# Joint attention in a new order: PSUM pairs by TensorE's steps, a narrow variance, rstd through memory

## The edit

The list of uses that deals out the PSUM pairs is now sorted by TensorE's own places. All five engines get new places, from a new entry "joint" of the table of places. On TensorE queries and second keys, the halves of the values and the turned halves change their order, and the variance moves from behind the queries to behind the scores. In all but the last two turns the variance is four matmuls into 32 partitions each, 64 columns wide; Ln and Exp work on 64 columns; SyncE stores the 256 numbers to DRAM (keep) and loads them back to all 128 partitions (wide), and `close` waits for that load.

```diff
@@ -201,6 +201,13 @@
             "kc": -5.22, "vc": -4.04, "qc": 5.02, "exp0": 11.71, "T0c": 14.71, "exp1": 14.74, "T1c": 15.62,
             "T2c": 15.74, "z": 20.48, "sq": 28.06, "ln": 30.80, "kbd": 10.17, "vz": 23.38, "keep": 41.04,
             "wide": 41.96}),
+    "joint": (16.6, {
+            "keep": 91.27, "wide": 110.15, "n0": 35.16, "n1": 40.20, "S0": 14.05, "S1": 14.98, "q": 8.68, "k1": -0.21,
+            "k2": 6.05, "V0": 12.26, "V1": 12.21, "T0": 30.29, "T1": 29.39, "heads": 32.31, "project_out": 37.89,
+            "variance": 48.25, "k1c": -1.44, "k2c": 6.42, "act_copy_values": 6.48, "e0": 14.17, "e1": 18.96,
+            "act_copy_turned": 27.53, "copy_heads": 29.20, "square": 40.91, "log_var": 45.02, "rstd": 53.46,
+            "m0": 13.13, "copy_queries": 11.30, "dve_copy_values": 11.38, "m1": 16.74, "s0": 13.68, "s1": 18.80,
+            "z0": 24.07, "z1": 24.35, "dve_copy_turned": 29.01, "residual": 44.24, "close": 74.92}),
 }
 
 
@@ -2534,6 +2541,9 @@
     CT, NB, HP, DJ = 256, 4, 4, 64
     INNER = 2 * HP * DJ
     NT = T // CT
+    BAND = CT // 4
+    PERIOD, place = PLACES["joint"]
+    rows_of = nc.dram_tensor("L3_xattn_rstd", (2, CT), F32, kind="Internal").ap()
     with ExitStack() as ctx:
         s = Scope(nc, ctx, "L3_xattn")
         wq, wk1, wk2, wv1, wv2, wo = (early.tile[n] for n in ("wq", "wk1", "wk2", "wv1", "wv2", "wo"))
@@ -2544,6 +2554,7 @@
         mx, z, rz = s.sbs("mx", [P, 2, 8]), s.sbs("z", [P, 2, 8]), s.sbs("rz", [P, 2, 8])
         On = s.sbs("On", [P, HP, CT])
         r, sq, rs = s.sbs("r", [P, CT]), s.sbs("sq", [P, CT]), s.sbs("rs", [P, CT])
+        bands = s.sbs("bands", [P, BAND])
         ps = ctx.enter_context(nc.psum_tensor("L3_xattn_ps", [P, 8, BANK], F32))
         wo_sum, wo_ready, bo_mm, bo_ready = (s.sem(x) for x in ("wo_sum", "wo_ready", "bo_mm", "bo_ready"))
         q_mm, k1_mm, k2_mm, v0_mm, v1_mm, o_mm, y_mm, var_mm = (s.sem(x) for x in (
@@ -2554,6 +2565,7 @@
             "s_mm", "max_ready", "sub_ready", "exp_ready", "sum_ready", "rz_ready", "norm_ready", "t_mm", "pt_ready"))
         r_ready, sq_ready, ln_ready, rs_ready, closed = (s.sem(x) for x in (
             "r_ready", "sq_ready", "ln_ready", "rs_ready", "closed"))
+        kept, wide_ready = s.sems("kept"), s.sems("wide_ready")
         block = ctx.enter_context(nc.Block())
         xres, cres, ident, cols = k["x"], k["ctx"], k["ident"], k["cols"]
         b_out = cols[:, col["L3_xattn_bo"]:col["L3_xattn_bo"] + 1]
@@ -2562,14 +2574,8 @@
 
         emptied = {"S0": sub_ready[0], "S1": sub_ready[1], "q": q_ready, "k1": k1_ready, "k2": k2_ready,
                    "V0": v0_ready, "V1": v1_ready, "T0": pt_ready[0], "T1": pt_ready[1], "O": on_ready}
-        uses = []
-        for t in range(-1, NT):
-            if t >= 0:
-                uses += [("S0", t), ("S1", t)]
-            if t + 1 < NT:
-                uses += [(n, t + 1) for n in ("q", "k1", "k2", "V0", "V1")]
-            if t >= 0:
-                uses += [("T0", t), ("T1", t), ("O", t)]
+        filled_at = {use: place["heads" if use == "O" else use] for use in emptied}
+        uses = [(use, t) for _, use, t in sorted((t * PERIOD + filled_at[use], use, t) for use in emptied for t in range(NT))]
         turn_of = {use: n for n, use in enumerate(uses)}
 
         def pair(name, t):
@@ -2586,6 +2592,28 @@
 
         def flat(banks):
             return banks.rearrange("p a c -> p (a c)")
+
+        def narrow(t):
+            return t < NT - 2
+
+        @block.sync
+        def _(sp):
+            def keep_rows(t):
+                if narrow(t):
+                    sp.wait_ge(rs_ready, t + 1)
+                    if t >= 2:
+                        sp.wait_ge(wide_ready[t % 2], 16 * (t // 2))
+                    sp.dma_start(rows_of[t % 2:t % 2 + 1, :].rearrange("o (j c) -> (o j) c", j=4), bands[t % 2][0:P:32, :]) \
+                        .then_inc(kept[t % 2], 16)
+
+            def spread_rows(t):
+                if narrow(t):
+                    sp.wait_ge(kept[t % 2], 16 * (t // 2 + 1))
+                    if t >= 2:
+                        sp.wait_ge(closed, t - 1)
+                    sp.dma_start(rs[t % 2][:], rows_of[t % 2:t % 2 + 1, :].to_broadcast([P, CT])).then_inc(wide_ready[t % 2], 16)
+
+            staggered(NT, PERIOD, (place["keep"], keep_rows), (place["wide"], spread_rows))
 
         @block.gpsimd
         def _(pool):
@@ -2598,7 +2626,7 @@
                                        ALU.mult).then_inc(norm_ready[j], 1)
                 return step
 
-            staggered(NT, 16.6, (26.8, normalise(0)), (40.8, normalise(1)))
+            staggered(NT, PERIOD, (place["n0"], normalise(0)), (place["n1"], normalise(1)))
 
         @block.tensor
         def _(pe):
@@ -2686,16 +2714,21 @@
 
             def variance(t):
                 pe.wait_ge(sq_ready, t + 1)
-                pe.matmul(ps[:, 6 + t % 2, CT:2 * CT], k["avg"][:], sq[t % 2][:], start=True, stop=True) \
-                    .then_inc(var_mm, 1)
+                if narrow(t):
+                    for j in range(4):
+                        v = pe.matmul(ps[32 * j:32 * j + 32, 6 + t % 2, CT:CT + BAND], k["avg"][:, 0:32],
+                                      sq[t % 2][:, j * BAND:(j + 1) * BAND], start=True, stop=True)
+                else:
+                    v = pe.matmul(ps[:, 6 + t % 2, CT:2 * CT], k["avg"][:], sq[t % 2][:], start=True, stop=True)
+                v.then_inc(var_mm, 1)
 
             early.wait(pe)
             pe.matmul(ps[:, 7, 0:2], k["center"][:], cols[:, col["L3_xattn_bo"]:col["L3_xattn_bo"] + 2],
                       start=True, stop=True).then_inc(bo_mm, 1)
-            staggered(NT, 16.6, (13.5, scores(0)), (14.9, scores(1)), (4.2, project("q", wq, xres, q_mm)),
-                      (0.0, project("k1", wk1, xres, k1_mm)), (5.1, project("k2", wk2, cres, k2_mm)),
-                      (9.4, values(0, v0_mm)), (11.9, values(1, v1_mm)), (29.3, turn(0)),
-                      (29.8, turn(1)), (32.3, heads), (33.3, project_out), (37.4, variance))
+            staggered(NT, PERIOD, (place["S0"], scores(0)), (place["S1"], scores(1)), (place["q"], project("q", wq, xres, q_mm)),
+                      (place["k1"], project("k1", wk1, xres, k1_mm)), (place["k2"], project("k2", wk2, cres, k2_mm)),
+                      (place["V0"], values(0, v0_mm)), (place["V1"], values(1, v1_mm)), (place["T0"], turn(0)),
+                      (place["T1"], turn(1)), (place["heads"], heads), (place["project_out"], project_out), (place["variance"], variance))
 
         @block.scalar
         def _(act):
@@ -2744,18 +2777,23 @@
 
             def log_var(t):
                 act.wait_ge(var_mm, t + 1)
-                if t >= 2:
+                if narrow(t):
+                    if t >= 2:
+                        act.wait_ge(kept[t % 2], 16 * (t // 2))
+                    act.activation(bands[t % 2][:], ps[:, 6 + t % 2, CT:CT + BAND], ACT.Ln, bias=k["eps5"]).then_inc(ln_ready, 1)
+                else:
                     act.wait_ge(closed, t - 1)
-                act.activation(rs[t % 2][:], ps[:, 6 + t % 2, CT:2 * CT], ACT.Ln, bias=k["eps5"]).then_inc(ln_ready, 1)
+                    act.activation(rs[t % 2][:], ps[:, 6 + t % 2, CT:2 * CT], ACT.Ln, bias=k["eps5"]).then_inc(ln_ready, 1)
 
             def rstd(t):
                 act.wait_ge(ln_ready, t + 1)
-                act.activation(rs[t % 2][:], rs[t % 2][:], ACT.Exp, scale=-0.5).then_inc(rs_ready, 1)
-
-            staggered(NT, 16.6, (0.2, copy_keys("k1", 0, k1_mm, k1_ready)),
-                      (5.9, copy_keys("k2", 1, k2_mm, k2_ready)), (7.4, copy_values),
-                      (11.0, exponent(0)), (16.7, exponent(1)), (25.5, copy_turned),
-                      (27.8, copy_heads), (35.5, square), (37.6, log_var), (38.3, rstd))
+                part = bands[t % 2][:] if narrow(t) else rs[t % 2][:]
+                act.activation(part, part, ACT.Exp, scale=-0.5).then_inc(rs_ready, 1)
+
+            staggered(NT, PERIOD, (place["k1c"], copy_keys("k1", 0, k1_mm, k1_ready)),
+                      (place["k2c"], copy_keys("k2", 1, k2_mm, k2_ready)), (place["act_copy_values"], copy_values),
+                      (place["e0"], exponent(0)), (place["e1"], exponent(1)), (place["act_copy_turned"], copy_turned),
+                      (place["copy_heads"], copy_heads), (place["square"], square), (place["log_var"], log_var), (place["rstd"], rstd))
 
         @block.vector
         def _(dve):
@@ -2832,14 +2870,17 @@
                     .then_inc(r_ready, 1)
 
             def close(t):
-                dve.wait_ge(rs_ready, t + 1)
+                if narrow(t):
+                    dve.wait_ge(wide_ready[t % 2], 16 * (t // 2 + 1))
+                else:
+                    dve.wait_ge(rs_ready, t + 1)
                 dve.wait_ge(v1_mm, t + 1)
                 dve.tensor_tensor(x_of(t), r[t % 2][:], rs[t % 2][:], ALU.mult).then_inc(closed, 1)
 
```

(8 more changed lines are left out.)

## What the kernel has to compute

```python
def _L3_xattn_ref(x1, x2, Wq1, Wk1, Wv1, Wk2, Wv2, Wo, bo):
    h, d = 8, 64
    q1 = split_heads(x1 @ Wq1, N1)
    k1 = split_heads(x1 @ Wk1, N1)
    v1 = split_heads(x1 @ Wv1, N1)
    k2 = split_heads(x2 @ Wk2, N2)
    v2 = split_heads(x2 @ Wv2, N2)
    k = jnp.concatenate([k1, k2], axis=1)
    v = jnp.concatenate([v1, v2], axis=1)
    sim = jnp.einsum('bihd,bjhd->bhij', q1, k) * d ** (-0.5)
    attn = jax.nn.softmax(sim, axis=-1)
    out = jnp.einsum('bhij,bjhd->bihd', attn, v).reshape(B, N1, h * d)
    return out @ Wo + bo
...
x = _layernorm(x + _L3_xattn_ref(x, ctx_1024, ...), axis=-1)   # (x - mean) / sqrt(var + 1e-5)
```

## The kernel as it stood

| | us |
|---|---|
| median of 3 runs | 4682.72 |
| profiled execution | 4688.23 |
| its span | 4686.4 |
| joint attention: first and last close of a turn begin at | 3795.1 and 4338.7 |
| of 140.60 us from 4040.00: TensorE busy | 136.92 |
| the same: VectorE busy | 94.84 |
| the same: ScalarE busy | 65.47 |
| the same: GpSimd busy | 30.49 |

### Its profile

The page is one execution under the profiler, slowest core; times in us unless marked ns, Lnnn a source line. Parts: engine busy times, 40 slices in busy tenths (PEclk is TensorE's granted clock), DMA queues, the critical chain, the costliest instruction groups (busy, mean ns, idle before and its releaser), DMA issues. The chain is left out here.

```text
span 4686.4 us, 103193 instructions
## 1 busy us (share of the span) xinstructions
PE 4274.3 (91%) x37959; PEld 2811.9 (60%) x37959; DVE 3281.4 (70%) x5060; ACT 3108.4 (66%) x5723; POOL 2000.1 (43%) x2268
## 2 busy tenths in 40 slices
PE   8989788899979996999999998799979999999888
PEld 6766556556767774444444444566656667776665
DVE  6768777467764335999999995733358866666748
ACT  6877677466774335999999997832258844444356
POOL 4444255114416771555555550077724412222327
PEclk9999899899989998999999998899989999999989
DMA  3000000000021114000000001211121000000110
GB/s 105 3 8 20 13 1 1 1 4 11 3 62 42 53 52 118 1 1 1 1 1 1 1 1 50 83 49 52 52 81 32 20 1 2 2 2 2 58 57 37
DMA packets 133012, 126.83 MB, mean 27 GB/s; under 512 B 21040, under 2 KB 113200, under 8 KB 131760
## 3 DMA queue, kind: packets, MB, share of 16 engines
q1 hardware_dynamic: 115120, 84.55, 6.0%
q0 software_dynamic: 17408, 35.69, 2.6%
HBM read 89.71 MB, written 30.47 MB: 26 GB/s over the span
## 5 line engine op out<-in xcount | busy, mean ns | idle before, releaser
L1410 POOL DMA_INDIRECT L_ffn_xg<-L_ffn_xrows,L_ffn_take x272 | 263.4, 968 | 280.2 <-DVE L_ffn_take L1705 198.0
L2596 POOL TENSOR_TENSOR L_xattn_E<-L_xattn_E,L_xattn_rz 128x1024 f32<-128x1024 f32 x64 | 123.8, 1934 | 468.5 <-DVE L_xattn_rz L2816 468.5
L1416 POOL DMA_INDIRECT L_ffn_yrows<-L_ffn_yo,L_ffn_put x272 | 268.4, 987 | 99.3 <-issue 58.9
L1474 PEld LDWEIGHTS L_ffn_ps<-L_ffn_early_down,L_ffn_mT 128*128 128x128 f32 x1904 | 246.7, 191 | 106.0 <-issue 80.4
L2104 POOL TENSOR_TENSOR L_attn_dn<-L_attn_ex,L_attn_den 128x504 f32<-128x504 f32 x64 | 130.7, 2042 | 354.9 <-issue 264.5
L1454 PE MATMUL L_ffn_ps<-L_ffn_up,L_ffn_xT 128*128 x544 | 258.6, 557 | 19.7 <-issue 8.9
L1474 PE MATMUL L_ffn_ps<-L_ffn_early_down,L_ffn_mT 128*128 x1904 | 259.0, 276 | 2.5 <-DVE L_ffn_yo L1735 1.3
L1899 PE MATMUL L_attn_ps<-L_attn_mix,L_attn_wck 128*128 128x512 f32 x512 | 240.6, 592 | 0.0
L1564 ACT ACTIVATE L_ffn_mT<-L_ffn_ps 128x512 f32<-128x512 f32 x136 | 81.2, 597 | 236.1 <-PE L_ffn_ps L1463 236.0
L1914 PE MATMUL L_attn_ps<-L_attn_rl,L_attn_wcv 128*128 128x512 f32 x512 | 234.4, 599 | 0.0
L361 POOL TENSOR_TENSOR L_attn_Kbd<-L_attn_Kt,main_head_of_row 128x1024 f32<-128x1024 f32 x64 | 121.2, 1893 | 253.2 <-ACT L_attn_Kt L536 129.6
(11 more groups left out here) (634 smaller groups left out, 13377.8 us busy)
## 6 DMA issues: line engine op xcount, KB each, us to landing
L_ffn_row_hot<-L_ffn_yrows SPq DMA_DIRECT2D x32, 256.0 KB, 2.9
L_ffn_col_hot<-L_ffn_yrows SPq DMA_DIRECT2D x32, 256.0 KB, 3.4
L_ffn_w<-in_L_ffn_e_W SPq DMA_DIRECT2D x32, 256.0 KB, 4.4
L_ffn_xrows<-L_ffn_xtok SPq DMA_DIRECT2D x42, 192.0 KB, 2.1
L_ffn_xg<-L_ffn_xrows,L_ffn_take POOLq DMA_INDIRECT x272, 2.5
L_ffn_yrows<-L_ffn_yo,L_ffn_put POOLq DMA_INDIRECT x272, 2.3
main_x<-in_xT SPq DMA_DIRECT2D x8, 512.0 KB, 8.3
main_ctx<-in_ctxT SPq DMA_DIRECT2D x4, 1024.0 KB, 10.1
```

Source lines behind the costliest of these rows:

```text
L1410: pool.indirect_dma_start(xg[t % RING][:], None, xrows, bass.IndirectOffsetOnAxis(ap=take[:, t:t + 1], axis=0)) \
L1416: pool.indirect_dma_start(yrows, bass.IndirectOffsetOnAxis(ap=put[:, t:t + 1], axis=0), yo[t % RING][:], None).then_inc(scattered[t % RING ...
L1474: g = pe.matmul(ps[1][:, 3, 0:P], mT[u][0:rows[a], a * P:(a + 1) * P], down[a][:, bass.ds(at, P)], start=(a == 0), stop=(a == FT - 1))
L2596: pool.tensor_tensor(E[u][:, j], E[u][:, j], rz[u][:, j].rearrange("p (a o) -> p a o", o=1).to_broadcast([P, 8, P]), ALU.mult).then_inc(no ...
```

## Expected

TensorE was taken to bound the kernel (busy 136.92 of 140.60 us). Gains of 10, 1.8, 5.4 and 2 us, summed as 19 us, less 3 us for memory, gave 4666.5 us, range 4656 to 4678.

## Measured

The edit saved 0.71% of the run time.

The changed kernel takes 4653.37 us (4652.43 to 4654.83, 4 runs) against 4685.31 us (4682.38 to 4688.02, 4 runs): a ratio of 0.9929, 95% interval 0.9915 to 0.9942.

What follows compares the result with a forecast made beforehand.

Steps and rivals of the forecast that it cites:

- the waits of the scores: TensorE's first score step waits for ScalarE to copy out the first turned block's pair: 10.3 us, counted as 10 us gained.
- the wait of the variance: On TensorE, 9.2 us waiting for the square, all in fill and drain; standing behind the scores takes away 2 us.
- the way through memory: rstd returns at about 12.6 us of a cycle, just meeting the copies; 0 to 0.2 us lost per turn, 3 us.
- The list of the pairs: New PSUM pair order gives the first score step a pair emptied earlier: 10 us, plus 1.8 us in the fill.
- The narrow variance: On TensorE, the variance moves the next step on by 0.25 us, not 0.43: 0.18 us in 30 turns, 5.4 us.
- a wait ahead of turn 1's first keys: In the fill, the old list holds back the first keys of turn 1 for 1.8 us; that goes too.

## Looking back

### Why the prediction came out too small

The direction held and the size didn't: 16 us were forecast and 31.9 us came. The main cause is that TensorE, which sets the time in this stage, lost more to waits than was counted, and lost nothing to the new way through memory. Two edits to the kernel before, the list of the PSUM pairs sorted by TensorE's own order and one tie in that order broken, take 25.0 of the 33.2 us that the stage lost; each alone takes 15.5 and 8.1 us. Three terms of the forecast failed: the waits of the scores were put at 10 us and were worth 18.3, the wait of the variance at 2 us and was worth 9.0, and the way through memory was charged with 3 us and cost none.

- **The list of the pairs: right in kind, too small.** The prediction counted one wait of the scores, 10 us, and called it the only large one. There were two. The first half of the scores waited for ScalarE's copy of the first turned half, and the step from turned block to scores went from 2.29 to 1.89 us, a little more than the 0.33 us that the trace named as idle. The second half waited for VectorE's copy of the second turned half: 0.21 us a turn, which stood in the trace only as an "issue" gap of 0.19 us on a weight load, a gap for which the profile names no cause. Together 0.61 us, 18.3 us in 30 turns. With the list alone in the old order 0.48 us of it came through, because TensorE then reached the projection out before ScalarE had copied the heads; with that copy moved ahead of an exponential the turn went from 17.07 to 16.94 us. On matmul groups that rotate through PSUM banks the Trainium skill (Perfetto Trace Analysis, Matmuls) says that the copying out of one then overlaps the next group's matmuls. The trace agrees: in the changed kernel VectorE's copy of a half of the values, 4060.13 to 4061.34, runs on into the turned halves that start at 4061.04. This case shows that the rotation must follow the order in which the steps really run: with the old list under the new order of the steps the same three pairs cost 3.6 us a turn more (20.4 against 16.76 us).
- **The wait of the variance: put in the wrong place.** The prediction saw 9.2 us of waiting for the square and booked all of it on fill and drain, with 2 us to gain. The number of waits would have told: nine variances waited, and the drain has two. The other seven stood in the middle of the stage, where a tie in the sorted places, decided by rounding, put the variance ahead of the queries; those turns took 18.84 instead of 17.55 us. With the place moved by 0.01 all of them took 17.55 us, and the stage 8.1 us less (7 x 1.29 = 9.0 us, less 0.67 us of two odd turns in that trace).
- **The narrow variance: right.** Four narrow matmuls take 0.25 us of TensorE's turn in place of 0.43 us, 5.4 us in 30 turns. What the prediction didn't see is that the move alone would have lost: in the run that left the variance wide in its new place behind the scores it took 0.63 us. A narrow variance in the old place wasn't run, so whether the narrowing gains as much without the move stays open. The Trainium skill (TensorEngine Tiling (Array Packing), Key Properties) says that a change of the tiling mode drains TensorE. The trace agrees in so far as the same wide matmuls take 0.20 us longer between 64x64 and 128x64 tiles (rows by columns of TensorE's array) than between 128x128 ones. That such a drain is the cause is not shown: the narrow ones change the tiling at the same place and take 0.25 us.
- **The way through memory: 3 us reckoned, nothing lost.** The close does wait, 2.2 us in each turn, 65.7 us on VectorE. But it ran 11.9 us after the first score (4058.06 - 4046.18), where the prediction had rstd back at 12.6 us of a cycle (it doesn't say where a cycle begins; the first score is taken here), and the copies of queries and values behind it ended 0.8 and 0.6 us before TensorE came to need them, as these lines of the changed kernel show:

```profile
4046.18 1.98 PE L2666 MATMUL L_xattn_ps<-L_xattn_Kt,L_xattn_Qt 64*64 64x128 f32 x64
...
4055.11 0.39 SPq L2614 DMA_DIRECT2D L_xattn_rs<-L_xattn_rstd  x1
...
4058.06 0.43 DVE L2878 TENSOR_TENSOR main_x<-L_xattn_r,L_xattn_rs 128x256 f32<-128x256 f32 x1 [2.22 <-DMA L_xattn_rs<-L_xattn_rstd]
...
4058.99 1.21 DVE L2815 TENSOR_SCALAR L_xattn_Qt<-L_xattn_ps 128x1024 f32<-128x1024 f32 x1
...
4060.13 1.21 DVE L2822 COPY L_xattn_V<-L_xattn_ps 128x1024 f32<-128x1024 f32 x1
...
4061.04 1.97 PE L2679 MATMUL L_xattn_ps<-main_ident,L_xattn_E 128*128 128x128 f32 x16
```

  The first turned half of the cycle starts at 4061.04 and needs the copy that ends at 4060.20; the second follows 0.95 us later, after half of the 1.89 us, and needs the one that ends at 4061.34. With the variance wide and nothing sent through memory the turn was 17.14 us, longer only by the variance's own 0.38 us, so there was nothing to win back.
- **Fill and drain: the gain in the fill held in part and was given back.** The prediction counted 1.8 us for a wait ahead of turn 1's first keys. That wait is gone, but the queries of turn 1 now wait 0.4 us for their pair, and from the first matmul to the first turned half it takes 22.73 us (3776.41 - 3753.68), before 24.04 us (3778.93 - 3754.89). From the first turned half of the 31st turn to the next stage it takes 33.38 us (4312.27 - 4278.89), before 32.26 us (4346.71 - 4314.45). In that drain the last turned blocks now stand still 4.3 us for GpSimd, where they waited 1.1 us before.

The sum from the traces: 18.3 for the scores, 9.0 for the tie, 5.4 for the narrow variance and 1.3 in the fill, less 1.1 in the drain, make 32.9 us, of 33.2 us measured for the stage.

### What to carry to other kernels

Buffers that are dealt out in rotation must be dealt in the order in which the filling engine really runs its steps; derive the list from the schedule, as this change does, and reorder no engine without it. Where steps are sorted by computed numbers, look for ties, and in the profile look at how often a wait occurs and where, not at its sum alone: nine waits of 1 us in a stage of 32 turns are no matter of fill and drain. A wait that opens inside a group of equal instructions can hide as an issue gap on the weight loads, so compare the step's duration from start to start with the same step elsewhere. The gap alone tells nothing: gaps of 0.17 us of the same kind stand at the head of steps that wait for nothing.

### What the runs showed that was not expected

- The same wide variance takes 0.43 us between two steps on the whole array and 0.63 us between steps on smaller tiles; four narrow ones between the same smaller tiles take 0.25 us. What makes the difference was not shown.
- Taking a wait off TensorE brought the next one out at once: 0.61 us of the scores' waits removed, 0.13 us of it lost again at the projection out until ScalarE's order was changed too.
- The code ahead of the stage is the same in all kernels, and yet the stage's first matmul began between 3748.60 and 3757.74 us in the traces. What varies there is open; it is why the experiments are read by the stage.
